# Layer norms by block inside a stage's last pass, and edge-bucket preparation after the first split, in a four-layer graph network

### Which function is being tuned?

```
x = layernorm(x + conv2(relu(conv1(x))))          # segment_sum(x[src], dst) @ w_rel + x @ w_root + b, twice
x = layernorm(x + L1(x))   # 5 steps: h = 0.2 * segment_sum(w[:, None] * h[row], col) + 0.8 * x
x = layernorm(x + L2(x))   # 10 steps: f = 0.9 * segment_sum(f[src] * edge_weight[:, None], dst) + 0.1 * x
x = layernorm(x + L3(x))   # edge gate (silu MLP, cosine cutoff), message, segment_sum by src, layernorm * gamma + beta
def _layernorm(x): return (x - mean) / sqrt(var + 1e-05)
```

### Which lines change?

The layer norm of a stage is moved into the loop over blocks of its last pass, and works on the seven tiles of the block just joined; what follows it (the scaling for l1 and its split in conv2, the copies in l1, the multiplication with the node vector in l2) goes by block too, each block raising `s_f` or `s_h`. ScalarE takes one square root per block. The degree terms are computed ahead of conv2's pass. The preparation of edge buckets and the cosine cutoff (`src_i` to `s_idx`) and the memset of `Fb[1]` move behind the first split, the preparation behind the first root products too.

```
-            sp.wait_ge(s_h, 1)
+            sp.wait_ge(s_h, BLOCKS)
...
+                    if last:      # ScalarE, at the end of a block
+                        sqrt(var[:, ds(block_at(kind, parity, j, BT), BT)], j + (norm_turn(kind) + 1))
...
-            def layernorm(to):
-                st.done(v.tensor_reduce(mean[:, :], TMP[:, :, :], AX, ALU.add))
...
+            def layernorm(to, tiles, turn):
+                n = BT if tiles is not ALL else TILES
+                bt = lambda t: t[:, tiles].unsqueeze(2).to_broadcast([P, n, D])
+                T, B_, small_, scl_, mean_, var_, fin_ = (t[:, tiles] for t in (TMP, B, small, scl, mean, var, fin))
+                st.done(v.tensor_reduce(mean_, T, AX, ALU.add))
...                                  # the same 16 operations, on the slices
+                v.wait_ge(s_sd, turn)
+                settle(v, 2)
...
                     elif kind == "conv2":
                         v.tensor_tensor(TMP[:, tiles, :], jv[:, :, 0:D], B[:, tiles, :], ALU.add).then_inc(s_joinrd, 1)
+                        v.wait_ge(s_joinrd, b + 2)
+                        layernorm(X[:, tiles, :], tiles, j + (norm_turn(kind) + 1))
+                        st.done(v.tensor_tensor(fn[:, tiles, 0:D], X[:, tiles, :], dinv[:, tiles].unsqueeze(2).to_broadcast([P, BT, D]), ALU.mult))
+                        st.done(v.tensor_scalar(B[:, tiles, :], fn[:, tiles, 0:D], A_L1, None, ALU.mult))
+                        if_fits(lambda: split(0, tiles), SPLIT_STEPS)
+                        v.sem_inc(s_f, 1)
...                                  # l1
                         if not last:
                             if_fits(lambda: split(1 - parity, tiles), SPLIT_STEPS)
-                            v.sem_inc(s_f, 1)
+                        else:
+                            st.done(v.tensor_tensor(TMP[:, tiles, :], fn[:, tiles, 0:D], sqd[:, tiles].unsqueeze(2).to_broadcast([P, BT, D]), ALU.mult))
+                            st.done(v.tensor_tensor(TMP[:, tiles, :], TMP[:, tiles, :], X[:, tiles, :], ALU.add))
+                            layernorm(X[:, tiles, :], tiles, j + (norm_turn(kind) + 1))
+                            settle(v, 2)
+                            v.tensor_copy(fn[:, tiles, 0:D], X[:, tiles, :])
+                            st.done(v.tensor_scalar(B[:, tiles, :], X[:, tiles, :], A_L2, None, ALU.mult))
+                        v.sem_inc(s_f, 1)
...                                  # l2
+                        else:
+                            st.done(v.tensor_tensor(TMP[:, tiles, :], fn[:, tiles, 0:D], X[:, tiles, :], ALU.add))
+                            layernorm(X[:, tiles, :], tiles, j + (norm_turn(kind) + 1))
+                            v.tensor_tensor(TMP[:, tiles, :], X[:, tiles, :], mvec[:, tiles].unsqueeze(2).to_broadcast([P, BT, D]), ALU.mult).then_inc(s_h, 1)
...
             if_fits(first_split, SPLIT_STEPS + 1)
             v.sem_inc(s_split, 1)
+            v.memset(Fb[1][:, :, :], 1.0)
             root(0)
+            n_real = N_EDGES // P
+            st.done(v.tensor_copy(src_i, srcT[:, :]))
...                                  # the preparation, word for word as before
+            v.scalar_tensor_tensor(edge3[:, :, 0], ewT[:, :], 1.0, w0, ALU.add, ALU.mult).then_inc(s_idx, 1)
+            v.wait_ge(s_idx, 1)
             for p_, par, kind, last, beside, count in PLAN:
                 if kind == "conv2":
                     if_fits(lambda: split(1, slice(0, TILES)), SPLIT_STEPS)
                     v.sem_inc(s_split, 1)
+                    st.done(v.tensor_scalar(sqd[:, :], deg[:, :], 1.0, None, ALU.add))
+                    st.done(v.reciprocal(dinv[:, :], sqd[:, :]))
+                    v.tensor_scalar(acoef[:, :], dinv[:, :], 1.0 - A_L1, None, ALU.mult).then_inc(s_var, 1)
+                    v.wait_ge(s_sd, 1)
+                    st.done(v.reciprocal(dinv[:, :], sqd[:, :]))
...
-                if kind == "conv2":
-                    layernorm(X[:, :, :])
...                                  # the whole-width norms behind the passes go
```

More of the change, by code:

```diff
@@ L518, in per_block, with norm_turn @@
             steps = {"conv1": 7 * 2, "conv2": 2 * 4, "l1": 4, "l2": 0}[kind]
+            if last:
+                steps += {"conv2": NORM_STEPS + 2 + SPLIT_STEPS, "l1": NORM_STEPS + 3, "l2": NORM_STEPS + 1}[kind]
             return (0 if kind != "l1" else 2 if last else 2 + SPLIT_STEPS) + (0 if beside is None else BG_GRP) + steps
+        NORM_STEPS = 15
+        def norm_turn(kind):
+            return {"conv2": 1, "l1": 1 + BLOCKS, "l2": 1 + 2 * BLOCKS}[kind]
+        LAST_NORMS = 1 + 3 * BLOCKS
         def falling(kind, parity):
@@ L980, in _, with sqrt @@
             root.n = 0
[L982 to L986, removed]
+            def sqrt(a, turn):
+                act.wait_ge(s_var, turn)
+                act.activation(a, a, ACT.Sqrt).then_inc(s_sd, 1)
             def one_pass(p, parity, kind, last, beside):
@@ L1009, in one_pass @@
                         act.copy(ST[0:D1, half * HALF:(half + 1) * HALF], part[h][0:D1, 0:HALF]).then_inc(s_evA, 1)
+                    if last:
+                        sqrt(var[:, ds(block_at(kind, parity, j, BT), BT)], j + (norm_turn(kind) + 1))
+            root()
             act.wait_ge(s_arg, 1)
             act.activation(ewT[:, :], ewT[:, :], ACT.Sin, bias=half_pi[:, :], scale=-PI / CUTOFF).then_inc(s_sin, 1)
-            root()
             for p_, par, kind, last, beside, count in PLAN:
@@ L1022, in _ @@
                     root()
-                if last:
-                    sqrt(var)
-                if kind == "conv2":
-                    sqrt(sqd)
+                    sqrt(sqd[:, :], 1)
             with act.Fori(0, UNITS // 2) as i:
@@ L1036, in _ @@
                     act.copy(LANE_T[u], pair[0][:, :]).then_inc(s_lane_t, 1)
-            sqrt(var)
-            sqrt(var)
+            sqrt(var[:, :], LAST_NORMS + 1)
+            sqrt(var[:, :], LAST_NORMS + 2)
         @block.tensor
@@ L1544, in _ @@
             settle(v, 2)
[L1547 to L1565, removed]
             def count_tile(h):
@@ L1609, in _ @@
             bc = lambda t: t[:, :].unsqueeze(2).to_broadcast([P, TILES, D])
-            v.memset(Fb[1][:, :, :], 1.0)
             st.done(v.tensor_copy(feats(Fb[0]), X[:, :, :]))
@@ new lines, in layernorm @@
+            def layernorm(to, tiles, turn):
[3 more added lines that the diff above has]
+                st.done(v.tensor_reduce(mean_, T, AX, ALU.add))
+                st.done(v.tensor_scalar(mean_, mean_, 1.0 / D, None, ALU.mult))
+                st.done(v.tensor_tensor(T, T, bt(mean), ALU.subtract))
+                st.done(v.tensor_reduce(small_, T, AX, ALU.max, apply_absolute_value=True))
+                st.done(v.tensor_scalar(small_, small_, SMALL, None, ALU.is_le))
+                st.done(v.tensor_scalar(scl_, small_, SHRINK, None, ALU.add))
+                st.done(v.tensor_tensor(B_, T, bt(scl), ALU.mult))
+                st.done(v.tensor_tensor(B_, B_, B_, ALU.mult))
+                st.done(v.tensor_reduce(var_, B_, AX, ALU.add))
+                st.done(v.scalar_tensor_tensor(fin_, var_, 2.0 ** 128 * SHRINK ** 2, small_, ALU.is_lt, ALU.max))
+                st.done(v.tensor_tensor(fin_, fin_, scl_, ALU.mult))
+                st.done(v.tensor_scalar(small_, small_, EPS, None, ALU.mult))
+                v.scalar_tensor_tensor(var_, var_, 1.0 / D, small_, ALU.mult, ALU.add).then_inc(s_var, 1)
+                v.wait_ge(s_sd, turn)
+                settle(v, 2)
+                st.done(v.reciprocal(var_, var_))
+                st.done(v.tensor_tensor(var_, var_, fin_, ALU.mult))
+                st.done(v.tensor_tensor(to, T, bt(var), ALU.mult))
@@ L1657, in place_some @@
+            ALL = slice(0, TILES)
             def place_some(p, kind, j):
@@ L1713, in one_pass @@
                             if_fits(lambda: split(1 - parity, tiles), SPLIT_STEPS)
-                            v.sem_inc(s_f, 1)
+                        else:
[6 more added lines that the diff above has]
+                        v.sem_inc(s_f, 1)
                     else:
                         v.scalar_tensor_tensor(fn[:, tiles, 0:D], jv[:, :, 0:D], 1.0 - A_L2, B[:, tiles, :], ALU.mult, ALU.add).then_inc(s_joinrd, 1)
+                        v.wait_ge(s_joinrd, b + 2)
                         if not last:
-                            v.wait_ge(s_joinrd, b + 2)
                             v.sem_inc(s_f, 1)
+                        else:
+                            st.done(v.tensor_tensor(TMP[:, tiles, :], fn[:, tiles, 0:D], X[:, tiles, :], ALU.add))
+                            layernorm(X[:, tiles, :], tiles, j + (norm_turn(kind) + 1))
+                            v.tensor_tensor(TMP[:, tiles, :], X[:, tiles, :], mvec[:, tiles].unsqueeze(2).to_broadcast([P, BT, D]), ALU.mult).then_inc(s_h, 1)
             def if_fits(body, steps):
@@ L1751, in _ @@
             v.sem_inc(s_split, 1)
```

(28 more changed lines are left out.)

### What does the profiler show before the change?

The page is one execution under the profiler, slowest core; times in us unless marked ns, Lnnn a source line. Parts: engine busy times, 40 slices in busy tenths (PEclk is TensorE's granted clock), DMA queues, the critical chain, the costliest instruction groups (busy, mean ns, idle before and its releaser), DMA issues.

```text
span 10290.2 us, 153797 instructions
## 1 busy us (share of the span) xinstructions
PE 8253.1 (80%) x49971; PEld 4268.0 (41%) x49971; DVE 4393.1 (43%) x10073; ACT 2422.1 (24%) x5988; POOL 4763.8 (46%) x3525
## 2 busy tenths in 40 slices
PE   3999999968899996999999999998888455555553
PEld 2444444435455553333333333332333344444443
DVE  5999999975644432000000000000000455555555
ACT  0567889940000000111111111100000111111111
POOL 5988888500000002455555555540000577777774
PEclk7999999978999998999999999999999555555555
DMA  1134335557899997999999999999999433333334
GB/s 32 46 143 186 151 151 216 233 168 273 306 349 364 364 355 284 390 375 367 390 372 380 374 373 386 375 376 410 389 388 410 97 62 63 63 62 62 62 62 40
DMA packets 1466717, 2559.28 MB, mean 249 GB/s; under 512 B 566629, under 2 KB 948741, under 8 KB 1445319
## 3 DMA queue, kind: packets, MB, share of 16 engines
q1 hardware_dynamic: 1347271, 2366.00, 63.0%
q0 software_dynamic: 111680, 114.40, 5.7%
q10 hardware_dynamic: 7536, 76.01, 1.9%
HBM read 2228.96 MB, written 359.04 MB: 252 GB/s over the span
## 4 chain that ended last, share of the span: by engine, by line
SPq 27%; PE 25%; DVE 22%; POOL 16%; issue 8%; DMA 3%; POOLq 0%; ACT 0%; DVEq 0%
PE ps L1203 21%; SPq L631 20%; POOL slots L805 15%; DVE B L1445 13%; DVE F L1443 6%; SPq L647 5%; DMA slots<-W_d 2%; PE ps L1213 1%; POOL work L805 1%; PE ps L1178 1%; PE ps L1172 1%; DVE ST L1695 0%; PE ps L1148 0%; PE ps L1166 0%; DMA slots<-coef_d 0%
## 5 line engine op out<-in xcount | busy, mean ns | idle before, releaser
L1203 PE MATMUL ps<-slots,F 128*49 128x448 f32 x13720 | 3121.5, 553 | 229.2 <-DMA slots<-W_d 228.6
L856 POOL DMA_INDIRECT coef_d<-work,IS x1568 | 1520.0, 969 | 3429.7 <-DVE work L1685 2978.3
L805 POOL DMA_INDIRECT slots<-hv_d,JS x1664 | 1623.9, 976 | 1668.1 <-DVE JS L1808 1162.1
L1203 PEld LDWEIGHTS ps<-slots,F 128*49 128x49 f32 x13720 | 982.0, 125 | 2099.2 <-issue 2076.5
L1109 PE MATMUL ps<-F,B 128*128 128x392 bf16 x7374 | 1655.8, 330 | 22.4 <-ACT B L943 20.1
L805 POOL DMA_INDIRECT slots<-rec_d,slots x160 | 1515.0, 9469 | 232.6 <-PE ps L1093 188.4
L1445 DVE SCALAR_TENSOR_TENSOR B<-side,slots 128x384 bf16<-128x384 bf16 x2458 | 1491.8, 607 | 0.0
L1203 PE MATMUL ps<-slots 128*49 128x448 bf16 x14406 | 1390.5, 354 | 62.5 <-DVEq L1800 41.5
L1292 PE MATMUL ps<-slots 128*128 128x49 f32 x3328 | 757.7, 415 | 778.5 <-DVE slots L1832 778.5
L1695 DVE COPY ST<-ps 49x448 f32<-49x448 f32 x238 | 149.4, 628 | 2353.5 <-PE ps L1203 2346.3
L1292 PEld LDWEIGHTS ps<-slots 128*128 128x128 f32 x3328 | 725.1, 330 | 822.0 <-issue 822.0
(11 more groups left out here) (279 smaller groups left out, 5965.5 us busy)
## 6 DMA issues: line engine op xcount, KB each, us to landing
slots<-W_d SPq DMA_DIRECT2D x917, 1568.0 KB, 18.5
slots<-Cb_d SPq DMA_DIRECT2D x686, 784.0 KB, 6.6
W_d<-slots SPq DMA_DIRECT2D x56, 2744.0 KB, 8.6
Cb_d<-slots SPq DMA_DIRECT2D x56, 1372.0 KB, 12.6
coef_d<-TMP ACTq DMA_DIRECT2D x8, 5355.0 KB, 16.3
slots<-coef_d SPq DMA_DIRECT2D x208, 204.0 KB
work<-ea_d SPq DMA_DIRECT2D x196, 160.0 KB
ea_d<-in_edge_attr ACTq DMA_DIRECT2D x25, 1250.0 KB, 6.2
```

The costliest lines, as they stand in the source:

```text
L805: return g.indirect_dma_start(out=to, out_offset=None, in_=table, in_offset=bass.IndirectOffsetOnAxis(ap=index, axis=0))
L856: g.indirect_dma_start(out=coef_d[:, :], out_offset=bass.IndirectOffsetOnAxis(ap=IS[q][:, c:c + 1], axis=0), in_=CO[:, q, c, :], in_offset ...
L1203: ins = nc.tensor.matmul(part[h][o:o + D1, 0:HALF].rearrange("p (u n) -> p u n", u=UPH), FP[parity][:, k % 3, t, 0:D1] if bf16 else Fb[par ...
```

### How fast was the old version?

| what | us |
|---|---|
| median of 3 runs | 10288.85 |
| lowest and highest | 10283.25, 10297.59 |
| the profiled execution, its time | 10292.18 |
| the profiled execution, its span | 10290.2 |

### What did the forecast say?

The kernel was taken as bound stage by stage: TensorE in the passes, VectorE's norm of 49 tiles at stage ends. Savings 31 (41 less 10) + 20 + 17 + 12 = 80 us; 10289 - 80 = 10209 us, range 10190 to 10232.

### Faster or slower?

The kernel now needs 0.73% less time.

The changed kernel took 10213.74 us (median of 4 runs, 10213.02 to 10221.95) and the kernel before, beside it on the same chip, 10290.18 us (10283.25 to 10297.59). The ratio is 0.9927, with a 95% interval from 0.9910 to 0.9945. The forecast was 10209 us.

The account below looks back on a forecast made before the run.

Parts of the forecast that it names:

- The size of a norm by block: Last passes: 0.52 us per operation over seven tiles against 2.62 over all; norm, scaling and split of one block 12 us.
- After l1, 20 us were forecast: After l1's last block: norm and copies of one block need about 10.5 us, so 20 us saved.
- after l2, 17: After the last l2 pass: 8013.8 to 8040.7 us become about 9.5 us, 17 us saved.
- conv2 would give back about 10 us: conv2's last pass: VectorE's 17 + 12 us and the join's 2 slightly exceed a block; blocks stretch 1.5 us each.
- the next pass can start on its first six chunks meanwhile: conv2's end: TensorE starts the next pass during the last block's norm, so 41 of 44 us go.
- 12 us would be left of the 13.8 us of preparation: Start: bucket preparation moved behind the first split, some 2 us may show at the first join, 12 us saved.
- The way to the other side: conv2 and l1's last pass: VectorE becomes the limit by 8 us a block, 14 blocks; about 10320 us; slower 0.02.
- The two terms that were too high: The 41 us saved at conv2's end and the 12 us saved by moving the bucket preparation.

### Why the prediction came out right, and what it missed

**The main cause** of the 76 us by which the median fell (10290.2 to 10213.7 us) is that TensorE no longer stands still while VectorE normalises 49 tiles at the end of three stages. Six sevenths of each norm now run under the stage's own last pass. A join is the short group of multiplications with which TensorE ends a block. Between conv2's last join and l1's first the time fell from 74.5 to 38.2 us, between l1's last join and l2's first work from 76.8 to 55.4 us, and between l2's last join and the memset ahead of the final stage from 29.4 to 12.1 us: 75.1 us in all. conv2's pass gives back 8.7 us. That leaves 66.4 us of the 78.6 us between the two profiled spans; the moved preparation adds 7.3 us, and 4.9 us lie in l2, the final stage and small differences, where the code is the same. On another chip, where the kernel before took 10279.7 us, the kernel took 10234.1 us with conv2's norm alone put back to whole width, 10215.4 us with the moved preparation alone put back, and 10273.5 us with the preparation alone moved. The norms of l1 and l2 were not put back in a run of their own. Their share rests on the traces: with the preparation alone moved, the two ends took 76.8 and 29.4 us as before, and in the five kernels with these norms by block 55.0 to 55.4 and 12.1 to 12.2 us.

**The size of a norm by block** was forecast from one operation of each width, 0.52 us on seven tiles against 2.62 us on all. It held: the norm, scaling and split of a block took 10.9 us in conv2 (forecast: 12). After l1, 20 us were forecast and 21.4 measured; after l2, 17 and 17.3. The width falls seven times and the operation only five times: 504 ns for a reduction of 336 elements a partition and 2604 ns for 2352 give, as a straight line through the two, 1.04 ns an element and 154 ns of fixed time. The Trainium skill, "VectorE: DVE Perf Modes", section "The TRN2 errata", tells of a fixed extra cost per instruction for operations that read SBUF. Its table has 58 cycles for VectorE from SBUF to SBUF, and beneath it stands a measured fixed term of about 150 cycles, by estimate 156 ns at 0.96 GHz; the trace agrees with the measured term and shows 154 ns.

**That conv2 would give back about 10 us** because VectorE's round there is longer than TensorE's was right: 8.7 us, blocks every 32.1 to 32.5 us in place of 30.8. The reason was shown by taking one of the two rankings (7.9 us) out of each block of conv2 and doing it in l1: the pass fell from 299.2 to 290.2 us, with the norm still in it. A part of the 8.7 us is not VectorE's: behind every wait of 2.2 to 2.5 us for its eviction TensorE's multiplications took up to 29.9 us in place of 28.2 us, at a lower granted clock, and these blocks lasted 32.4 to 32.5 us where VectorE alone would have let them last about 32.1 us. By estimate that is up to 1 us over the pass, and the forecast had no such term. VectorE's busy share alone would not have said so, since it is busy only 25.4 us of 32: the rest is waiting for the join, and gaps between operations that depend on each other.

**That "the next pass can start on its first six chunks meanwhile", so that 41 us of conv2's stop go,** is the step that was too high: 36.4 us. TensorE may start on chunk 0 right after the join, but stood still for 5.9 us first, while VectorE was in the middle of the norm and nobody's data were missing. With one branch around conv2's and l1's passes in TensorE's program in place of three the stop was gone, and the stretch fell by 7.0 us, to 31.2 us; the like stop ahead of the last l1 pass, 5.7 us here and 5.6 us in the kernel before, went with it. So without the stop the stretch is 43.3 us shorter than before, more than the 41 forecast: the block behind the long stop had taken 30.4 us, where one without a stop takes 28.1 us. In the kernel before, TensorE's wait at conv2's end was 41.5 us and ran through VectorE's operations, and two packets of instructions were loaded under it, in its first 6 us; the change uncovered this entry into new code. The Trainium skill, "Runtime: NRT & Kernel Launch", section "Instruction fetch mechanics", says that a taken branch to a page of code that is not loaded must wait for a DMA. The traces agree: within each stop two packets of 16 KB of instructions were loaded, starting 3.3 us apart, and TensorE went on 0.1 to 0.4 us after the second had started. With one branch neither the pair nor the stop was there, and the jumps back inside l1's loop show no stop in either kernel. How much of a stop is the load itself stays open.

**That 12 us would be left of the 13.8 us of preparation** was too high too: 7.3 us. The first block starts 12.8 us sooner, but VectorE evicts late, behind the preparation and seven counts: TensorE waits 5.2 us for it where 0.9 us is usual. From the block's start to the first join it takes 3.2 us longer than before (34.6 us against 31.3 us), where 2 us were forecast, and the second join comes another 2.6 us later (33.4 us behind the first, against 30.8 us), which was not foreseen at all. TensorE's granted clock fell around this pause. The stretches around the first join of the changed kernel show 0.89, then 0.50, the lower of the two levels (1.2 against 2.4 GHz), then 0.76:

```profile
2303.00:2307.00 4.00, 0.00 (x0) 0.00 (x0) 3.49 (x5) 0.00 (x0) 0.00 (x0) 0.89 1.06 381
2307.00:2311.00 4.00, 3.65 (x18) 3.36 (x20) 0.37 (x3) 0.00 (x0) 0.00 (x0) 0.50 0.43 154
2311.00:2315.00 4.00, 4.00 (x36) 2.04 (x34) 3.59 (x5) 0.00 (x0) 0.00 (x0) 0.76 0.00 0
```

The join took 3.21 us there and 1.76 us elsewhere, and the block behind it 29.3 us in place of 28.1 us. The same kernel with the preparation ahead of the split had its first join right behind the block and took 6.8 us longer to conv1's last join.

**The way to the other side**, VectorE becoming the limit by 8 us a block in 14 blocks, did not come: the excess is 1.3 to 1.7 us a block, in conv2 alone.

The sum was near in part by luck. The two terms that were too high (5 us each) were met by 1.3 us less given back in conv2, by 1.4 us more at l1's end, and by terms forecast at nothing: 3.4 us in l2 and 1.5 us in the final stage, where the code is the same. Four traces of one chip had l2 within 1.2 us of each other, and what made the 3.4 us stays open. The total is therefore better than its parts.

### What carries over to other kernels?

A whole-width step behind a loop on a half-idle engine can go into the loop's last turn; what it is worth here is its duration less one block's share, per end of stage. Before doing so add up the engine's whole round in that loop, waits and gaps between dependent operations included, not its busy time. And ask what was hidden under the stop that goes: here an entry into a new branch of TensorE's program, 7 us with the slower block behind it.

### What did the runs show of the hardware that was not expected?

- At two entries of TensorE's program into a new branch it stood still for 5.9 and 5.7 us, 7 us each with what followed. With one branch around all these passes neither stop is there (30.8 us from join to join at the last l1 pass). The profile puts one stop down to "issue" and the other to a semaphore that happened to rise then.
- A pause of 5.2 us ahead of the first join was followed by the lower clock (0.50, the join at 3.21 us); after a pause of 3.8 us, in the kernel with one ranking in each block of conv2, the join took 1.77 us and the granted clock fell behind it, in the next block (29.8 us in place of 28.2 us):

```profile
2304.00:2308.00 4.00, 3.16 (x22) 2.31 (x24) 1.71 (x6) 0.00 (x0) 0.00 (x0) 0.81 0.83 298
2308.00:2312.00 4.00, 4.00 (x36) 2.05 (x34) 3.56 (x4) 0.00 (x0) 0.00 (x0) 0.77 0.10 20
```
- Pauses of 2.2 to 2.5 us were enough for this in conv2's pass: the multiplications behind each took 29.6 to 29.9 us in place of 28.2 us. The granted clock behind the first such pause was 0.72, then 0.85 in stretches of 4 us, after 1.00 ahead of it. Behind the pauses of 0.9 us the multiplications took 28.2 us.
